# Query rows copied head by head into a zeroed tile by three queues, first weight groups loaded behind the inputs, and small inputs split early

## The chip, the cores and the metric

The kernel runs on all eight cores of one Trainium2 chip, with the same program on each. Core 2b+h computes half h of batch row b: 512 of its 1024 tokens as queries, all 1024 as keys. The cores don't exchange data. The metric is the device time in microseconds of the slowest core; times are medians of several runs.

## The reference

One transformer block with layer norms behind both sums, in f32:

```python
# attention: 4 x 1024 tokens of 256, 16 heads of 16
allowed = (bi[:, None] == bi[None, :]) | is_global[:, None] | is_global[None, :]   # blocks of 128; block 0 is global
qkv = x @ w_qkv.T + b_qkv
scores = jnp.einsum('bhqd,bhkd->bhqk', q * scale, k) + mask
out = jnp.einsum('bhqk,bhkd->bhqd', jax.nn.softmax(scores, axis=-1), v)
x = _layernorm(x + (out @ w_out.T + b_out))
# feed-forward: 64 routed experts (hidden 64, 8 of them weighted per token) and 2 shared ones (hidden 512)
probs = jax.nn.softmax(xf @ router_w + router_b, axis=-1)
tw, ti = jax.lax.top_k(probs, 8); tw = tw / jnp.sum(tw, axis=-1, keepdims=True)
routed = sum_e cw_e[:, None] * (jax.nn.silu(xf @ W1_e + B1_e) @ W2_e + B2_e)
x = _layernorm(x + routed + shared)
```

Every expert is computed for every token; experts outside a token's eight have weight 0.

## The kernel before

**Precision.** Products in f32 are made of f16 ones. A tensor is split into a high part (rounded to f16, by ScalarE) and a low part (the rest, by VectorE, a `scalar_tensor_tensor` that reads the raw tensor and the high part); high by high, high by low and low by high are accumulated in PSUM.

**Order of the work.** Each engine has its own list of instructions, written out by hand, and semaphores order the engines among each other. The stages are:

1. Inputs. SP loads `wa` (attention weights) and `xk` (tokens) in five DMAs (`s_in`); ScalarE's queue issues the bias rows and three small inputs (`rwraw`, `b2raw`, `bcol`, counted by `s_small`). `input_high` and `input_low` split them in steps; step `VALUE_STEP` is the value weights, step `OUT_STEP` those of the output projection.
2. Projections. Six PSUM tiles in the order `PROJECTIONS` (keys 0, keys 1, queries, for feature halves 0 and 1); `qk_high` on ScalarE and `qk_low` on VectorE evict each as a high and a low part. `s_qkh` and `s_qkl` count the parts, `evicted` says how many there are after each projection. The values follow (`half_values` on TensorE, `values` on ScalarE).
3. Stacks. 16 heads form four quads; a quad has two pairs of heads. A scores product contracts over 96 rows: three places of 32 rows (two heads of 16), which hold high, low and high keys (`ks`) against high, high and low queries (`qz`). The two heads of a pair share the key rows, and in the queries of head `e` the rows of the other head are zero. DMAs copy the parts from the projection's layout into the stacks, group by group (`STACK_GROUPS`: quad 0 pair 0; quad 0 pair 1; quad 1; quads 2 and 3). The zeros come from `hm`, a column of the scale or zero for each row: ScalarE and VectorE evict every query projection twice, once for each head. Rows 96 and 97 of `qz` hold a quad's row maxima (high and low part), which SP copies there once they are known.
4. Maxima and scores. TensorE computes scores once for their row maxima (`maxima`, 12 for each quad, VectorE reduces them in `maximum`, through a ring of PSUM banks), 24 of them, those of quads 0 and 1, ahead of the first real scores. `rows` (TensorE) and `max_rows` (VectorE) bring a quad's maxima into one row. `scores(0)` waits for them in `qz` (`s_row`). Then come `scores`, exponentials on ScalarE, `sum_values`, and for each quad `output_back`, `normalize` and `features`, the last two being VectorE's and TensorE's part of the attention's output.
5. Output projection, layer norm, router, and 40 chunks of the feed-forward products, 10 weight groups of four chunks each. GpSimd splits the first six groups (`split_group`, some 9 us each: four scalings L429, four high parts L432, four subtractions L435) during the attention, from two tiles `graw[0]` and `graw[1]`, and issues the load of group g+2 after group g. ScalarE and VectorE split the last four.

GpSimd's list begins with the constant rows of `ks`, the first part of the bias rows, the load of group 0, zeros in rows 96 to 127 of `qz`, the second part of the bias rows, `ident` (for transposes), the keys of groups 1 and 2, and the load of group 1. TensorE waits for `ident` (`s_pool`) ahead of the first maxima. The last weight step and the low parts of the small inputs stand in VectorE's ring list, behind the row maxima of the last quad.

## Time and profile before

| | us |
|---|---|
| median of three runs (lowest, highest) | 220.59 (219.92, 222.27) |
| the profiled execution | 218.38 |
| its span on the slowest core, core 2 | 216.6 |
| spans of the other cores | 204.1 to 209.2 |
| busy on core 2: TensorE, VectorE, ScalarE, GpSimd | 186.0, 129.0, 108.9, 77.9 |

The span runs from the first to the last instruction of a core; the execution is 1.8 us longer. All times inside the trace count from the span's start. TensorE's granted clock is given as a share of its full speed: 1.00 is the higher of two levels (2.4 GHz), 0.50 the lower (1.2 GHz). A share of DMA is the mean busy share of the core's 16 DMA engines in a stretch.

### The profile page before, as it was taken

The page shows a single profiled execution, that of the slowest core. Times are in us where ns is not written, and L with a number is a line of the kernel's source. Part 1 is how long each engine was busy: PE and PEld are TensorE (multiplying, and loading weights), DVE is VectorE, ACT ScalarE, POOL GpSimd, SP SyncE. Part 2 cuts the span into 40 slices and gives each one's busy share as a digit, 9 for nine tenths or more (in the row PEclk, how much of TensorE's full clock was granted, in tenths as well). Part 3 has the DMA queues.
Part 4 walks back from the last instruction along what each step waited for, and adds up shares of the span by engine and source line. Part 5 has one row for each costly group of instructions (what it writes and reads, how often), then busy time and mean ns, then how long its engine had stood idle before and what let it go on. Part 6 is the DMA issues. An engine that isn't in the chain of part 4 may idle for free.

```text
span 216.6 us, 4264 instructions; the slowest of 8 cores (204.1 to 216.6 us)
## 1 busy us (share of the span) xinstructions
PE 186.0 (86%) x1740; PEld 125.3 (58%) x1740; DVE 129.0 (60%) x254; ACT 108.9 (50%) x171; POOL 77.9 (36%) x100
## 2 busy tenths in 40 slices
PE   0399754939999469997999999999999999999990
PEld 0146533516665337585867666666666666666680
DVE  4486962947796950116475543669777844444474
ACT  0638110235767305246795745666668544444452
POOL 6299998989999999100000000000000000000000
PEclk9999996797999955599999999999999999999998
DMA  5926799952324050500000189992580800000002
GB/s 90 296 73 219 164 244 215 242 154 103 113 88 171 27 185 12 194 3 0 3 0 3 24 198 211 213 236 115 197 185 18 186 3 0 0 3 0 0 3 97
DMA packets 8155, 23.21 MB, mean 107 GB/s; under 512 B 1268, under 2 KB 2036, under 8 KB 6856
## 3 DMA queue, kind: packets, MB, share of 16 engines
q1 hardware_dynamic: 6304, 13.72, 26.9%
q0 software_dynamic: 1392, 8.98, 13.1%
q8 instruction: 14, 0.23, 0.5%
q10 hardware_dynamic: 440, 0.24, 0.4%
q14 instruction: 5, 0.04, 0.1%
HBM read 19.11 MB, written 0.66 MB: 91 GB/s over the span
## 4 chain that ended last, share of the span: by engine, by line
PE 75%; DMA 11%; DVE 8%; ACT 1%; SPq 1%; issue 1%; DVEq 0%; ACTq 0%
PE ps L889 50%; PE ps L1030 6%; PE ps L1056 5%; DMA qz<-xk 4%; PE ps L898 4%; DMA qz<-mrl 3%; DMA xk<-x_keys 3%; PE ps L983 2%; DVE rwl L634 2%; PE ps L1043 2%; DVE xk L629 1%; SPq L353 1%; PE ps L987 1%; PE ps L1195 1%; PE ps L1004 1%
## 5 line engine op out<-in xcount | busy, mean ns | idle before, releaser
L889 PE MATMUL ps<-gh,probs 128*128 128x256 f16 x320 | 54.3, 273 | 0.0
L889 PE MATMUL ps<-xh,gh 128*128 128x512 f16 (+1 forms) x172 | 47.8, 364 | 0.7 <-ACT xh L514 0.7
L545 ACT ACTIVATE wa<-ps,bcol 128x512 f32<-128x512 f32 x40 | 27.3, 686 | 34.5 <-PE ps L889 34.5
L889 PE MATMUL ps<-gl,probs 128*128 128x256 f16 x160 | 43.6, 273 | 0.0
L889 PEld LDWEIGHTS ps<-gh,probs 128*128 128x128 f16 x320 | 31.3, 98 | 11.3
L502 ACT ACTIVATE probs<-ps 128x1024 f32<-128x1024 f32 (+1 forms) x24 | 22.3, 952 | 25.5 <-PE ps L1043 14.2
L655 DVE TENSOR_REDUCE mx<-ps 128x2 f32<-128x512 f32 x32 | 20.4, 683 | 11.8 <-PE ps L983 11.7
L435 POOL TENSOR_TENSOR gl<-graw,gh 128x512 f16<-128x512 f32 x24 | 26.9, 1146 | 0.0
L889 PE MATMUL ps<-xh,gl 128*128 128x512 f16 (+1 forms) x86 | 24.3, 364 | 0.0
L889 PEld LDWEIGHTS ps<-xh,gh 128*128 128x128 f16 x172 | 16.6, 98 | 11.2 <-ACT xh L514 1.2
L775 DVE TENSOR_TENSOR probs<-xk,probs 128x512 f16<-128x512 f32 x32 | 21.9, 685 | 0.1
L556 ACT ACTIVATE probs<-xk 128x512 f16<-128x512 f32 x32 | 20.0, 624 | 2.8 <-DVE xk L770 2.8
L770 DVE TENSOR_TENSOR xk<-wa,qz 128x512 f32<-128x512 f32 x16 | 11.1, 692 | 14.4 <-ACT wa L545 14.4
L1030 PE MATMUL ps<-qz,ks 128*128 128x64 f16 (+2 forms) x176 | 16.4, 244 | 3.3 <-DMA qz<-mrl 3.3
L983 PE MATMUL ps<-ks,qz 128*128 128x256 f16 x64 | 12.4, 306 | 6.5 <-DMA qz<-xk 5.3
L889 PEld LDWEIGHTS ps<-gl,probs 128*128 128x128 f16 x160 | 15.7, 98 | 1.8
L432 POOL TENSOR_SCALAR gh<-graw 128x512 f16<-128x512 f32 x24 | 14.6, 629 | 0.0
L429 POOL TENSOR_SCALAR graw<-graw 128x512 f32<-128x512 f32 x24 | 14.1, 616 | 1.0 <-DMA graw<-w_ffn 0.9
L898 PE MATMUL ps<-xh,wah 128*128 128x512 f16 (+2 forms) x20 | 6.0, 345 | 9.0 <-ACT xh L452 9.0
L889 PEld LDWEIGHTS ps<-xh,gl 128*128 128x128 f16 x86 | 8.4, 98 | 8.9
L1030 PEld LDWEIGHTS ps<-qz,ks 128*128 128x128 f16 x176 | 10.2, 108 | 5.4 <-DMA qz<-mrl 3.5
L1056 PE MATMUL ps<-probs,vs 128*17 128x64 f32 (+2 forms) x352 | 13.3, 295 | 0.0
(155 smaller groups left out, 270.0 us busy)
## 6 DMA issues: line engine op xcount, KB each, us to landing
graw<-w_ffn POOLq DMA_DIRECT2D x8, 1024.0 KB, 5.2
qz<-gate_rows SPq DMA_DIRECT2D x8, 512.0 KB, 6.9
ks<-gate_rows SPq DMA_DIRECT2D x4, 512.0 KB, 15.1
graw<-w_ffn SPq DMA_DIRECT2D x2, 1024.0 KB, 5.5
xk<-x_keys SPq DMA_DIRECT2D x2, 512.0 KB, 8.1
qz<-xk SPq DMA_DIRECT2D x3, 256.0 KB, 10.2
wa<-w_attn SPq DMA_DIRECT2D x2, 256.0 KB, 6.7
wa<-w_attn SPq DMA_DIRECT2D x1, 512.0 KB, 10.2
```

Of the source, the lines that this page charges most:

```text
L432: pool.tensor_scalar(high[:, cols], src[:, cols], 1.0, 1.0, ALU.mult, ALU.mult).then_inc(s_split, 1)
L435: pool.tensor_tensor(low[:, cols], src[:, cols], high[:, cols], ALU.subtract).then_inc(s_split, 1)
L502: act.activation(probs[unit % 2][:, 2 * c:2 * c + 2, 0:w], ps[:, score_bank(n, 0):score_bank(n, 0) + 2, 0:w], ACT.Exp, scale=HD**-0.5 / SQ ...
L545: act.activation(hs[c % 4], ps[:, c % U_BANKS, :], ACT.Silu, bias=bcol[:, c:c + 1], scale=1.0 / (SX * SW)).then_inc(s_silu, 1)
L556: act.activation(hh[c % 4], hc[c % 4], ACT.Copy).then_inc(s_hh, 1)
L655: dve.reduce_max(dst, src, axis=AX.X).then_inc(s_free, 1)
L775: dve.tensor_tensor(hl[c % 4], hc[c % 4], hh[c % 4], ALU.subtract).then_inc(s_hl, 1)
L889: last = pe.matmul(dst, s, m, start=start and n == 0, stop=stop and n == len(terms) - 1, skip_group_check=skip)
L898: pe.matmul(ps[:, n, dst], (wah, wal)[a][:, k, col0:col0 + 128], (xh, xl)[b][:, k, tokens], start=start and k == 0 and a == b == 0, stop=F ...
L983: last = pe.matmul(ps[:, bank, 256 * (t % 2):256 * (t % 2) + 256], qz[:, q, c, e, TB * t:TB * t + TB], keys, start=True, stop=True)
L1030: last = pe.matmul(ps[:, score_bank(n, e), dst:dst + w], ks[:, q, c, TB * i:TB * i + TB], qz[:, q, c, e, src:src + w], start=q < NQ - 1 or ...
L1056: last = pe.matmul(ps[32 * g:32 * g + HD + 1, SUMS, dst:dst + w], vs[:, i, 4 * q + g, :], probs[unit % 2][:, g, src:src + w], start=u == 0 ...
```

## The change

- Queries. `qk_high` and `qk_low` evict a query projection once, unmasked, into `qh` and `ql`; `hm` is gone. VectorE zeroes the whole of `qz` behind its first memsets (`s_qzero`), GpSimd no longer zeroes rows 96 to 127. `stack_queries` copies the 16 rows of single heads, each a DMA for one head and one place: six DMAs for a group instead of three, each with a quarter of the bytes.
- Queues. SP issues the queries of group 0's first head and of groups 1 and 3, GpSimd those of group 0's second head, ScalarE those of group 2, behind `values(0)`.
- Weights. SP issues the loads of weight groups 0 and 1 right behind the inputs (`s_early`). GpSimd loads group 2 ahead of the subtractions of group 1 and group 3 behind them.
- Small inputs. `input_high(OUT_STEP)`, and the high and low parts of `rwraw` and `b2raw`, stand ahead of the first projection eviction on ScalarE and VectorE. `rwraw` and `b2raw` lie in the tile of the probabilities, the parts of `b2` in tiles of their own.
- GpSimd. `ident` comes right behind the constant rows of `ks`, and both parts of the bias rows directly one after the other.

The diff, without lines that only rename semaphores and places:

```diff
         gate = khf[:, 2 * NT * E:4 * NT * E].rearrange("p (t e) -> p t e", t=NT)
         xkf, waf = (w[:, :, :].rearrange("p k n -> p (k n)") for w in (xk, wa))
-        qmh, qml = (xkf.bitcast(f16)[:, 4 * Q * r:4 * Q * r + 4 * Q].rearrange("p (c e n) -> p c e n", c=2, e=2)
-                    for r in range(2))
+        qh, ql = (xkf.bitcast(f16)[:, 2 * Q * r:2 * Q * r + 2 * Q].rearrange("p (c n) -> p c n", c=2)
+                  for r in range(2))
         hc = [xkf[:, Q * r:Q * r + Q] for r in range(4)]
         hs = [waf[:, Q * r:Q * r + Q] for r in range(4)]
...
         y = probs[0][:, 2:4, :].rearrange("p g n -> p (g n)").rearrange("p (t d) -> p t d", t=NT)
-        rwraw, b2raw = sb("rwraw", [128, KD, E])[:, :, :], sb("b2raw", [128, D])[:, :]
+        rwraw = probs[0][:, 0, 0:KD * E].rearrange("p (k e) -> p k e", k=KD)
+        b2raw = probs[0][:, 1, 0:D]
         halves = probs[1][:, :, :].rearrange("p g n -> p (g n)").bitcast(f16)
         hh = [halves[:, Q * r:Q * r + Q] for r in range(4)]
...
                 for to, rows, quads, pair in stack_rows(group, places):
                     engine.dma_start(ks[to, quads, pair, :], part[rows, pair, :]).then_inc(signal, 16)
-        def stack_queries(engine, group, signal):
-            _, pairs = STACK_GROUPS[group]
+        def stack_queries(engine, group, signal, heads=(0, 1)):
+            quads, pairs = STACK_GROUPS[group]
+            q0, c0 = quads[0], pairs[0]
+            quad = slice(q0, q0 + 2) if len(quads) == 2 else q0
+            pair = slice(c0, c0 + 2) if len(pairs) == 2 else c0
             done = 3 * pairs[-1] + 2
-            for part, places, ready in ((qmh, (0, 1), s_qkh), (qml, (2,), s_qkl)):
+            for part, places, ready in ((qh, (0, 1), s_qkh), (ql, (2,), s_qkl)):
                 engine.wait_ge(ready, evicted[done])
-                for to, rows, quads, pair in stack_rows(group, places):
-                    engine.dma_start(qz[to, quads, pair, :, :], part[rows, pair, :, :]).then_inc(signal, 16)
+                for e in heads:
+                    first = 64 * (q0 // 2) + 32 * e
+                    rows = slice(first, first + 32) if len(quads) == 2 else slice(first + q0 % 2, first + 32, 2)
+                    for r in places:
+                        to = slice(PAIR * r + HD * e, PAIR * r + HD * e + HD)
+                        engine.dma_start(qz[to, quad, pair, e, :], part[rows, pair, :]).then_inc(signal, 16)
         @block.sync
...
         def _(sp):
             for n, (is_weight, k, cols) in enumerate(INPUT_LOADS):
                 dst, src = (wa, w_attn) if is_weight else (xk, x_keys)
                 sp.dma_start(dst[:, k, cols], src[:, k, cols]).then_inc(s_in[n], 16)
+            for g in range(2):
+                sp.dma_start(graw[g][:, :], w_ffn[g, :, :]).then_inc(s_early[g], 16)
             stack_keys(sp, 0, s_stk[0])
-            for group in range(len(STACK_GROUPS)):
-                if group == len(STACK_GROUPS) - 1:
-                    stack_keys(sp, group, s_stk[group])
-                stack_queries(sp, group, s_stk[group])
+            sp.wait_ge(s_qzero, 1)
+            stack_queries(sp, 0, s_stk[0], (0,))
+            stack_queries(sp, 1, s_stk[1])
+            stack_keys(sp, 3, s_stk[3])
+            stack_queries(sp, 3, s_stk[3])
             for q in range(NQ - 1):
                 sp.wait_ge(s_free, ring_index("rows", q) + 1)
...
             pool.memset(ks[KROWS:128, :, :, :].rearrange("p q c n -> p (q c n)").bitcast(f32), SROW_PAIR)\
                 .then_inc(s_pool, 1)
             pool.wait_ge(s_pool, 1)
+            pool.memset(ident[:, :], 0.0).then_inc(s_pool, 1)
+            pool.wait_ge(s_pool, 2)
+            pool.affine_select(out=ident[:, :], in_=ident[:, :], compare_op=ALU.not_equal, fill=1.0,
+                               base=0, pattern=[[-1, 128]], channel_multiplier=1).then_inc(s_pool, 1)
+            pool.wait_ge(s_pool, 3)
             pool.wait_ge(s_blo, 2 * 16)
             split_bias(slice(0, B_OUT), 0)
-            load_group(0)
-            pool.memset(qz[KROWS:128, :, :, :, :].rearrange("p q c e n -> p (q c e n)").bitcast(f32), 0.0)\
-                .then_inc(s_pool, 1)
-            pool.wait_ge(s_pool, 2)
             split_bias(slice(B_OUT, BW), 1)
-            pool.memset(ident[:, :], 0.0).then_inc(s_pool, 1)
-            pool.wait_ge(s_pool, 3)
-            pool.affine_select(out=ident[:, :], in_=ident[:, :], compare_op=ALU.not_equal, fill=1.0,
-                               base=0, pattern=[[-1, 128]], channel_multiplier=1).then_inc(s_pool, 1)
             def split_group(g):
                 src, high, low = graw[g % 2], gh[:, g, :], gl[:, g, :]
                 done = 3 * NP * g
-                pool.wait_ge(s_raw[g % 2], 16 * (g // 2 + 1))
+                if g < 2:
+                    pool.wait_ge(s_early[g], 16)
+                else:
+                    pool.wait_ge(s_raw[g % 2], 16 * (g // 2))
                 for cols in W_PIECES:
                     pool.tensor_scalar(src[:, cols], src[:, cols], SW, 1.0, ALU.mult, ALU.mult).then_inc(s_split, 1)
                 for n, cols in enumerate(W_PIECES):
                     pool.wait_ge(s_split, done + n + 1)
                     pool.tensor_scalar(high[:, cols], src[:, cols], 1.0, 1.0, ALU.mult, ALU.mult).then_inc(s_split, 1)
...
                 for n, cols in enumerate(W_PIECES):
+                    if g == 1 and n == 0:
+                        load_group(2)
                     pool.wait_ge(s_split, done + NP + n + 1)
                     pool.tensor_tensor(low[:, cols], src[:, cols], high[:, cols], ALU.subtract).then_inc(s_split, 1)
                 pool.wait_ge(s_split, done + 3 * NP)
-                if g + 2 < NG:
+                if g >= 1:
                     load_group(g + 2)
-            pool.wait_ge(s_pool, 4)
+            pool.wait_ge(s_pool, 3)
+            pool.wait_ge(s_qzero, 1)
+            stack_queries(pool, 0, s_key[0], (1,))
             for group in range(1, len(STACK_GROUPS) - 1):
                 stack_keys(pool, group, s_key[group])
-            load_group(1)
             for g in range(POOL_GROUPS):
                 split_group(g)
...
             def qk_high(n):
                 act.wait_ge(s_prj, n + 1)
                 is_key, c, h = PROJECTIONS[n]
-                if is_key:
-                    act.activation(kh[:, c, X_HALF[h]], ps[:, n, :], ACT.Copy, scale=SQ / (SX * SW)).then_inc(s_qkh, 1)
-                else:
-                    act.wait_ge(s_hm, 8)
-                    for e in range(2):
-                        act.activation(qmh[:, c, e, :], ps[:, n, :], ACT.Copy, scale=hm[:, e:e + 1]).then_inc(s_qkh, 1)
+                dst = kh[:, c, X_HALF[h]] if is_key else qh[:, c, :]
+                act.activation(dst, ps[:, n, :], ACT.Copy, scale=SQ / (SX * SW)).then_inc(s_qkh, 1)
             def values(n):
                 act.wait_ge(s_vals, n + 1)
...
             act.dma_start(rwraw, router_w).then_inc(s_small, 16)
             act.dma_start(b2raw, b2).then_inc(s_small, 16)
             act.dma_start(bcol[:, :], hidden_bias).then_inc(s_small, 16)
-            for step in range(VALUE_STEP + 1):
+            for step in range(OUT_STEP + 1):
                 input_high(step)
+            act.wait_ge(s_small, 3 * 16)
+            act.activation(rwh[:, :, :], rwraw, ACT.Copy, scale=SW).then_inc(s_smh, 1)
+            act.activation(b2h, b2raw, ACT.Copy, scale=SW).then_inc(s_smh, 1)
             for n in range(6):
                 qk_high(n)
-            for n in range(4):
+            values(0)
+            stack_queries(act, 2, s_stk[2])
+            for n in range(1, 4):
                 values(n)
-            input_high(OUT_STEP)
-            act.wait_ge(s_small, 3 * 16)
-            act.activation(rwh[:, :, :], rwraw, ACT.Copy, scale=SW).then_inc(s_smh, 1)
-            act.wait_ge(s_bstep, 6)
-            act.activation(b2h, b2raw, ACT.Copy, scale=SW).then_inc(s_smh, 1)
-            act.wait_ge(s_pool, 4)
+            act.wait_ge(s_pool, 3)
             act.activation(ident_sw, ident[:, :], ACT.Copy, scale=SW).then_inc(s_isw, 1)
             act.wait_ge(s_gx, 3)
             for row in (0, 32):
...
             dve.memset(braw[:, :], 0.0).then_inc(s_bzero, 1)
             dve.memset(ones[:, :], SX).then_inc(s_init, 1)
             dve.memset(ones_out[:, :], SC).then_inc(s_init, 1)
-            for row in range(0, 128, 32):
-                for e in range(2):
-                    dve.memset(hm[row:row + 32, e:e + 1], SQ / (SX * SW) * (row // 32 % 2 == e)).then_inc(s_hm, 1)
             dve.memset(gx[:, :, :, :], -3.0e38).then_inc(s_gx, 1)
             dve.memset(last_rows[:, :], 0.0).then_inc(s_gx, 1)
             dve.memset(row_pick[:, :], 0.0).then_inc(s_gx, 1)
...
                 dve.memset(eps[:, j:j + 1], value).then_inc(s_init, 1)
             dve.memset(vs[:, :, :, :].rearrange("p t h d -> p (t h) d")[:, :, HD:HD + 1], 1.0).then_inc(s_init, 1)
+            dve.memset(qz[:, :, :, :, :].rearrange("p q c e n -> p (q c e n)").bitcast(f32), 0.0).then_inc(s_qzero, 1)
             def input_low(step):
                 _, scale, raw, high, low = input_parts(step)
                 dve.wait_ge(s_high, step + 1)
...
             def qk_low(n):
                 is_key, c, h = PROJECTIONS[n]
-                if is_key:
-                    dve.wait_ge(s_qkh, evicted[n])
-                    dve.scalar_tensor_tensor(kl[:, c, X_HALF[h]], ps[:, n, :], SQ / (SX * SW), kh[:, c, X_HALF[h]],
-                                             ALU.mult, ALU.subtract).then_inc(s_qkl, 1)
-                else:
-                    dve.wait_ge(s_qkh, evicted[n])
-                    for e in range(2):
-                        dve.scalar_tensor_tensor(qml[:, c, e, :], ps[:, n, :], hm[:, e:e + 1], qmh[:, c, e, :],
-                                                 ALU.mult, ALU.subtract).then_inc(s_qkl, 1)
+                high, low = (w[:, c, X_HALF[h]] if is_key else w[:, c, :] for w in ((kh, kl) if is_key else (qh, ql)))
+                dve.wait_ge(s_qkh, n + 1)
+                dve.scalar_tensor_tensor(low, ps[:, n, :], SQ / (SX * SW), high, ALU.mult, ALU.subtract)\
+                    .then_inc(s_qkl, 1)
             def small_lows():
...
                 dve.scalar_tensor_tensor(b2l, b2raw, SW, b2h, ALU.mult, ALU.subtract)\
                     .then_inc(s_sml, 1)
-            for step in range(VALUE_STEP + 1):
+            for step in range(OUT_STEP + 1):
                 input_low(step)
+            small_lows()
             for n in range(6):
                 qk_low(n)
             dve.wait_ge(s_gx, 3)
...
                         half_values(j)
             values_after(0)
-            pe.wait_ge(s_pool, 4)
+            pe.wait_ge(s_pool, 3)
+            pe.wait_ge(s_qzero, 1)
             for n in range(NSTEPS + 2):
                 for r, (kind, q, m) in enumerate(ring_entries):
                     if ring_step[r] != n or r == LAST_ROWS:
```

VectorE's list behind the row maxima of the last quad, before (L663 to L669 are `max_rows`, L618 the last weight step, L634 and L636 the small inputs, L681 and L683 `normalize`):

```order
L663 TENSOR_REDUCE ps<-ps 16x64
L667 TENSOR_SCALAR last_rows<-ps 16x128
L669 SCALAR_TENSOR_TENSOR last_rows<-ps,last_rows 16x128
L618 SCALAR_TENSOR_TENSOR wal<-wa,wah 128x2x256
L634 SCALAR_TENSOR_TENSOR rwl<-rwraw,rwh 128x128
L636 SCALAR_TENSOR_TENSOR braw<-b2raw,braw 128x256
L681 RECIPROCAL rc<-ps 128x16
L683 TENSOR_TENSOR kl<-ps,rc 128x4x64
```

And in the changed kernel, at the same place:

```order
L667 TENSOR_REDUCE ps<-ps 16x64
L671 TENSOR_SCALAR last_rows<-ps 16x128
L673 SCALAR_TENSOR_TENSOR last_rows<-ps,last_rows 16x128
L684 RECIPROCAL rc<-ps 128x16
L686 TENSOR_TENSOR kl<-ps,rc 128x4x64
```

The three splits are gone from between `max_rows` and `normalize`. They now stand in VectorE's list of the input stage, behind the zeroing of `qz` and the other splits and ahead of the first low part of a projection (`kl`; queries are `xk<-ps`, in whose tile `qh` and `ql` lie). The changed kernel there:

```order
L621 MEMSET qz 128x4096
L626 SCALAR_TENSOR_TENSOR wal<-wa,wah 128x512
L626 SCALAR_TENSOR_TENSOR xl<-xk,xh 128x512 x2
L626 SCALAR_TENSOR_TENSOR wal<-wa,wah 128x512
L626 SCALAR_TENSOR_TENSOR xl<-xk,xh 128x512 x2
L626 SCALAR_TENSOR_TENSOR wal<-wa,wah 128x2x256 x2
L637 SCALAR_TENSOR_TENSOR rwl<-probs,rwh 128x128
L639 SCALAR_TENSOR_TENSOR b_low<-probs,b_high 128x256
L632 SCALAR_TENSOR_TENSOR kl<-ps,kh 128x512 x2
L632 SCALAR_TENSOR_TENSOR xk<-ps,xk 128x512
```

Before, the list went from one `wal<-wa,wah 128x2x256` to the projections, and each query projection took two operations. SP's list from the last input on, before (sizes are partitions x elements):

```order
L359 DMA wa<-w_attn 128x2x512
L344 DMA ks<-kh 32x1024 [waits qk_high]
L344 DMA ks<-kh 32x1024
L344 DMA ks<-kl 32x1024 [waits qk_low]
L353 DMA qz<-xk 32x1024 [waits qk_high]
L353 DMA qz<-xk 32x1024
L353 DMA qz<-xk 32x1024 [waits qk_low]
```

And in the changed kernel:

```order
L367 DMA wa<-w_attn 128x2x512
L369 DMA graw<-w_ffn 128x2048 x2
L345 DMA ks<-kh 32x1024 [waits qk_high]
L345 DMA ks<-kh 32x1024
L345 DMA ks<-kl 32x1024 [waits qk_low]
L361 DMA qz<-xk 16x512 [waits qk_high,queries_zeroed]
L361 DMA qz<-xk 16x512
L361 DMA qz<-xk 16x512 [waits qk_low]
```

Two weight loads of 1 MB stand in SP's queue ahead of the first keys, and a query copy has 16 partitions of 512 elements where it had 32 of 1024.

## Rows read from the trace of the kernel before

**Rows 1.** Spans of the cores

```profile
core 0: 205.0 us, clock 0.972
...
core 2: 216.6 us, clock 0.933
...
core 5: 209.2 us, clock 0.971
```

**Rows 2.** Chain of waits, core 2 (start us, us, what)

```profile
71.65 5.08 DVE rwl L634
...
97.34 0.39 ACT kh L522
```

**Rows 3.** Timeline of GpSimd, core 2 (start us, us, operation, count)

```profile
72.09 4.48 POOL L435 TENSOR_TENSOR gl<-graw,gh 128x512 f16<-128x512 f32 x4
```

**Rows 4.** Chain of waits, core 0

```profile
70.45 0.62 DVE rwl L634
71.06 0.75 DVE braw L636
...
85.78 0.39 ACT kh L522
```

**Rows 5.** Timeline of TensorE, core 0 (brackets: idle time before, and its releaser)

```profile
44.96 1.03 PE L1030 MATMUL ps<-qz,ks 128*128 128x512 f16 x2 [6.86 <-DMA qz<-mrl]
...
72.58 0.63 PE L1013 MATMUL ps<-ident,kl 128*128 128x128 f32 x4 [1.02 <-DVE kl L683]
```

**Rows 6.** Timeline of TensorE, core 5

```profile
27.23 0.60 PE L983 MATMUL ps<-ks,qz 128*128 128x256 f16 x4 [2.62 <-issue]
...
36.30 0.84 PE L983 MATMUL ps<-ks,qz 128*128 128x256 f16 x4 [1.97 <-DMA qz<-xk]
...
49.58 1.03 PE L1030 MATMUL ps<-qz,ks 128*128 128x512 f16 x2 [5.71 <-DMA qz<-mrl]
```

**Rows 7.** Chain of waits, core 5

```profile
3.13 3.44 ACTq L473
...
25.69 0.58 SPq L353
...
40.29 9.25 DMA qz<-mrl
```

**Rows 8.** Stretches of core 5 (from:to, us, engines' busy us, PEclk, DMA share, GB/s)

```profile
14.00:18.00 4.00, 4.00 (x27) 2.13 (x26) 3.98 (x3) 1.14 (x2) 3.82 (x3) 1.00 0.05 15
...
36.00:48.00 12.00, 7.06 (x55) 4.71 (x55) 7.64 (x15) 2.13 (x7) 9.90 (x15) 0.81 1.04 215
```

**Rows 9.** DMA issues, core 2 (count, KB each, median us to landing)

```profile
graw<-w_ffn POOLq DMA_DIRECT2D x8, 1024.0 KB, 5.2
...
qz<-xk SPq DMA_DIRECT2D x3, 256.0 KB, 10.2
```

**Rows 10.** Stretches of core 0, as in rows 8

```profile
47.00:50.00 3.00, 3.00 (x22) 2.05 (x20) 2.29 (x6) 1.42 (x3) 2.67 (x5) 0.50 0.30 60
51.00:52.00 1.00, 1.00 (x10) 0.11 (x2) 0.24 (x1) 0.99 (x1) 1.00 (x3) 1.00 1.09 459
```

**Rows 11.** Timeline of VectorE, core 5

```profile
1.09 1.18 DVE L602 MEMSET braw<- 128x1344 f32 x1 [1.09 <-PEq L1323]
...
10.91 0.69 DVE L618 SCALAR_TENSOR_TENSOR wal<-wa,wah 128x512 f16<-128x512 f32 x1 [7.01 <-ACT wah L452]
...
16.41 2.13 DVE L618 SCALAR_TENSOR_TENSOR wal<-wa,wah 128x512 f16<-128x512 f32 x1
19.36 0.69 DVE L624 SCALAR_TENSOR_TENSOR kl<-ps,kh 128x512 f16<-128x512 f32 x1 [0.83 <-ACT kh L458]
```

**Rows 12.** Timeline of ScalarE, core 5

```profile
18.73 0.60 ACT L458 ACTIVATE kh<-ps 128x512 f16<-128x512 f32 x1 [3.01 <-PE ps L914]
...
20.48 1.27 ACT L462 ACTIVATE xk<-ps,hm 128x512 f16<-128x512 f32 x2 [0.28 <-PE ps L914]
...
30.94 0.60 ACT L466 ACTIVATE vs<-ps 128x512 f32<-128x512 f32 x1 [5.70 <-PE ps L889]
```

20 lines of the change are left out of this document (8 added, 12 removed).

## The prediction

> **What bounds the kernel now.** I began with the spans of the eight cores, because the time is that of the slowest: core 2 needs 216.6 us, the seven others at most 209.2 (core 5) [rows 1]. So one core's mishap and a stage common to all have to be told apart. The launch took 218.38 us, 1.8 more than the span; the median of the three timed runs, 220.59, is another 2.2 higher.
>
> The mishap is in core 2's chain of waits. VectorE's L634, a split of 128 columns, takes 5.08 us there; the same step takes 0.62 on core 0 [rows 2, 4]. The reason stands on GpSimd: core 2's four L435 subtractions begin at 72.09 and run 4.48 us [rows 3]; L634, begun at 71.65, ends when they end. On core 0 the three splits were through by 71.8 (71.06 + 0.75), before its subtractions. Meanwhile TensorE stood, and afterwards ran at half the granted clock: from L634 to L522 core 2 needs 97.34 - 71.65 = 25.7 us, core 0 85.78 - 70.45 = 15.3. The mishap costs 10.4 us. All four times shown lie near 220, so I take it to befall some core in most runs.
>
> The common stage is the start. On core 0 TensorE stands 6.86 us before the first scores (44.96), on core 5 5.71 us (49.58), both for the copy of the row maxima into `qz` [rows 5, 6]. This copy holds only 4 KB, yet on core 5 it takes 9.25 us [rows 7], because the DMA engines are full (share 1.04 from 36 to 48 us) while they were empty (0.05) from 14 to 18 [rows 8]. From the first scores to the end both cores take 160 us (205.0 - 44.96; 209.2 - 49.58), so whatever is won before the scores goes through to the end.
>
> **The change, part by part.** *Late splits.* The last weight split and the two small ones (L618, L634, L636) leave VectorE's queue between the last row maxima and `normalize`. On core 2 that returns the 10.4 us. On an ordinary core TensorE waits 1.02 us at L1013 [rows 5]: -1.0. Behind them VectorE's operations of the attention have one operand in PSUM, so no pair of that kind meets there.
>
> *Query copies.* The copied bytes of `qz` fall from 1.57 MB (96 rows of 16 KB) to 0.79; keys stay at 1.57. ScalarE makes two query evictions instead of four, of 0.63 us each (1.27 for two [rows 12]), VectorE likewise. GpSimd loses its zeroing of `qz`, VectorE gets one of 4096 columns. From 1344 columns in 1.18 us that is 3.6 us, in its empty time until the first split at 10.9 [rows 11]; if that cover were gone it would cost up to 3.6.
>
> *Weights.* Groups 0 and 1 are issued behind the inputs and move while the engines are empty; group 2 moves out from between the stacks. Two loads leave the full stretch. One costs 5.2 us alone, or 2.3 at the 459 GB/s that a window with such a load reaches [rows 9, 10]. But they now stand ahead of the first key copies in SP's queue. Begun at 14 they are through between 18.6 (2.1 MB at 459) and 24.4 (twice 5.2); SP can issue the keys just before the third eviction, at 20.5 [rows 12]. That is 0 to 2 us of delay for the first maxima, which come some 2 us of copying later.
>
> *Early splits.* Three operations now stand ahead of the first projection eviction on ScalarE: a weight half (0.6) and two smaller ones. Core 5 has 3.01 us of idle time there [rows 12], which covers them if the small inputs have landed. On VectorE the three cost 0.7 + 0.6 + 0.75 = 2.1 us against 0.83 of idle time: 1.2 late, and up to 2.5 where GpSimd's bias splits, now back to back, hold them up as one held L618 (2.13 instead of 0.69) [rows 11]. The single query eviction gives 1.3 back. VectorE's third low part, which ends group 0, is between 0.1 earlier and 1.2 later. ScalarE's six copies of group 2 (0.58 each to issue [rows 7], 3.5 in all) lie in its 5.70 us of idle time between values 0 and 1 [rows 12].
>
> *Waits.* SP, GpSimd and TensorE now wait for the zeroed `qz`, long before they get there. ScalarE waits for VectorE's last low query ahead of the last two copies of group 2; values 1 to 3 queue behind that, in the same idle time.
>
> *Sum, on core 5, the slowest without the mishap.* First maxima: 27.2 as before (26 to 30 by the terms above). From there to the point where TensorE had only the row maxima to wait for (49.58 - 5.71 = 43.87) it took 16.6 us, of which 1.97 was a wait for group 2 [rows 6], now issued earlier by ScalarE: 14.7. The scores could start at 41.9. Do the row maxima land by then? Their copy was issued at 40.29, 13.1 us after the first maxima, 11.1 without the wait: 38.3. The copies and two loads, 5.2 MB, took from 20.5 to 49.5; 2.36 MB at that rate take 13.1, so the engines are clear near 34, or 38 if the weights push back the start by 4. Yes: the scores start at 42 instead of 49.6, -7.7. Without the idle stretch TensorE doesn't fall to the lower of its two levels, 1.2 of 2.4 GHz, which core 0 ran at (0.50) from 47 to 50 [rows 10]. Five us at half clock, from its first scores on, are worth 0 to 2.5: -1.5. So 209.2 - 7.7 - 1.0 - 1.5 = 199.0, and 1.8 outside the span: 200.8. This goes by the profiled execution. Its distance to the median, 2.2, came mostly from the mishap, and I add half: **202 us**.
>
> **Rivals.** *(a) Narrow copies.* A copy now writes 16 partitions instead of 32. For it: the 256 KB query copies take 10.2 us, so width or row size limits them more than bytes do, when 128 partitions move 1 MB in 5.2 [rows 9]. If half the width means half the rate, the query copies take as long as before, and only the two loads leave the full stretch: 29.0 - 4.6 = 24.4, the row maxima land near 45, TensorE waits 3 us, and the clock's 1.5 are lost too. 209.2 - 4.6 - 1.0 + 1.8 + 1.1 = 206.5. Against it: three queues now keep copies to different partitions in flight. The Trainium skill, SBUF — State Buffer, section Door 1: The DMA port swizzle, has the rule behind this: partitions 0 to 15 reach 4 of the 16 ports, 104 GB/s at 1 MiB, and 0 to 31 reach 8, 189 GB/s. By that the narrower copies save nothing; no row here shows a copy of 16 partitions.
>
> *(b) A later start.* Core 5's chain runs through ScalarE's issue of one small load, 3.44 us [rows 7]. Two more commands of SP at that time can hold up ScalarE's next loads as well, and the small inputs, landing late, then gate the first eviction. One more stall of that size: 202 + 3.4 = 205.4, and with as much again beyond the idle time, up to 208.
>
> *(c) The change doesn't end the mishap,* because VectorE meets GpSimd at another place: 202 + 10.4 = 212.4. Against it: the operations that were held in the trace are splits with both inputs in SBUF, and none is left in VectorE's queue beside the weight splits of the attention. The early ones can't meet a weight split, since GpSimd's first one stands behind its query copies, which wait for low parts that follow those splits.
>
> *(d) Slower.* The weights ahead of the keys choke the start. A launch over 222.8 needs the first maxima 21 us later, at 48, so the two loads would have to run at about 65 GB/s from 14 to 46; then some 224. The row on the full stretch, 215 GB/s in all [rows 8], speaks against it.
>
> *(e) Nothing changes:* what is won at the start is lost behind the row maxima of the second and third quad, whose copies now meet the loads of groups 2 to 4. For all 18 us to go, each would have to hold TensorE for 9, as long as the copy of the first quad took in all. About 220.
>
> The Trainium skill, DMA: Bandwidth & Descriptors, section Issuing engines are not separate DMA queues, says that several issuing engines save only issue time. The share of 1.04 agrees, and nothing in the sum is credited to the three queues but group 2's earlier issue; without that 1.97 the forecast would be 2 us higher.
>
> **How the numbers follow.** Forecast 202, chance 0.66; (a) 0.14; (b) 0.10; (c) 0.06; (d) 0.02; (e) 0.02. The low end takes the first maxima at 26 and the whole 2.5 us of clock: 209.2 - 8.9 - 1.0 - 2.5 = 196.8, without the half distance 198.6 in all, less 1.6 if every core starts as early as core 0 does against core 5: 197. The high end takes in (a) and (b): 208. Some 4 in 100 lie below, 12 above. About 1% either way is what a measurement of this kernel can tell from no change: faster 0.96, same 0.02, slower 0.02.
>
> **What would show it.** No VectorE operation over 2 us after 40 us, and no core 7 us behind its die. First scores between 40 and 43 on the slowest core, with under 1 us of wait for the row maxima and a granted clock near 1.0 behind them; DMA share high from 14 to 20 and falling before 36. A wait of 3 us or more for the row maxima is (a); a first projection after 13 us, or an eviction that waits for small inputs, is (b). The prediction is wrong if the first maxima start after 30 us, or if a core still falls 10 us behind.

## The result and the profile after

The changed kernel takes 205.8 us (median of four runs, 204.08 to 207.8), the kernel before 220.25 (219.56 to 222.27) beside it: a ratio of 0.930, 95% interval 0.921 to 0.940. The forecast was 202, range 197 to 208. Medians here hold all runs; ratios and their intervals leave out runs with one die at a lower clock and runs over 1.5% above the kernel's fastest, here the 207.8.

The profiled execution is the highest of the four (207.8). Its spans, against [rows 1]:

```profile
core 0: 201.4 us, clock 0.988
core 1: 206.0 us, clock 0.973
core 2: 202.8 us, clock 0.977
core 3: 199.2 us, clock 0.996
```

The 10 us outlier is gone; cores 4 to 7 lie at 200.0 to 201.7. Core 1 sets the time. Its chain of waits, to be held against [rows 7]:

```profile
3.13 2.75 ACTq L482
...
7.16 12.32 DMA bcol<-hidden_bias
...
20.15 1.26 DVE rwl L637
...
25.82 3.17 DMA qz<-xk
...
29.19 1.01 PE ps L983 x4
...
41.48 6.26 DMA qz<-mrl
```

A load of 20 KB (`bcol`, which nobody needs yet) stands on the chain for 12.3 us, since it travels beside the weights issued ahead of it (11.5 to 14.1 us on the eight cores, 6.3 to 9.3 before); then a query copy, and at last the row maxima copy still does. On core 0, where the projections were early, ScalarE shows the first of these alone:

```profile
18.51 0.31 ACT L488 ACTIVATE rwh<-probs 128x128 f16<-128x128 f32 x1 [3.89 <-DMA bcol<-hidden_bias]
18.73 0.40 ACT L489 ACTIVATE b_high<-probs 128x256 f16<-128x256 f32 x1
19.03 1.06 ACT L471 ACTIVATE kh<-ps 128x512 f16<-128x512 f32 x2
```

The first key eviction comes at 19.03; before it came at 15.49. TensorE's waits on core 1 (us in total, times, longest), which answer to [rows 5, 6]:

```profile
PE ps L983 <- DMA qz<-xk: 5.1, 1, 5.1
PE ps L1030 <- DMA qz<-mrl: 2.6, 1, 2.6
```

The wait has moved from the scores to the first maxima: 3.0 to 5.7 us on every core, and behind it the clock falls to its lower level on all cores but core 3. Core 1 waits at both places. Its stretches, columns as in [rows 8]:

```profile
28.00:32.00 4.00, 2.81 (x19) 2.31 (x20) 1.88 (x3) 0.00 (x0) 4.00 (x8) 0.50 0.53 116
32.00:36.00 4.00, 4.00 (x44) 3.01 (x41) 2.38 (x6) 0.60 (x1) 4.00 (x5) 0.71 1.03 161
36.00:40.00 4.00, 3.67 (x38) 2.21 (x36) 4.00 (x9) 0.60 (x1) 3.91 (x7) 1.00 1.08 123
```

The DMA engines are full (1.03, 1.08) until 40, but move 161 and 123 GB/s there, where [rows 8], with a weight load among the copies, showed 215. Yet it is not these copies that the row maxima of core 1 wait for: the engines stand idle when that copy is issued at 41.48.

```profile
41.00:42.00 1.00, 0.75 (x8) 0.34 (x7) 1.00 (x3) 0.00 (x0) 0.97 (x3) 1.00 0.00 0
42.00:43.00 1.00, 1.00 (x15) 0.71 (x12) 1.00 (x4) 0.00 (x0) 1.00 (x1) 1.00 0.02 4
```

Just ahead of it GpSimd issues the load of weight group 2, which the change has moved to this place:

```profile
41.32 0.62 POOL L407 DMA_DIRECT2D graw<-w_ffn  x1
```

The row maxima travel as two copies of 4 KB, a high and a low part. The one issued at 40.86, ahead of the load, moves from 42.0 to 42.3; the other, issued at 41.48 behind it, moves only from 45.6 to 46.9, behind most of the load, whose packets begin at 43.0. On the seven other cores the load was issued 1.4 to 2.4 us behind the second copy, and TensorE waits at most 0.4 us. The first scores start there at 40.0 to 42.6 (44.4 to 49.6 on the eight cores before) and at 47.8 on core 1. From there to the end it takes 158.2 to 161.2 us, no less than before (159.3 to 160.8 without core 2).

The mishap of [rows 2, 3] has a small heir on core 2, at the layer norm's shift `nmr`, two columns of SBUF against each other (VectorE, then GpSimd):

```profile
82.67 2.69 DVE L741 SCALAR_TENSOR_TENSOR nmr<-mv,rstd 128x1 f32<-128x1 f32 x1
```

```profile
80.86 4.48 POOL L447 TENSOR_TENSOR gl<-graw,gh 128x512 f16<-128x512 f32 x4
```

One element per partition takes 2.69 us (0.16 on the next tile), and ends where GpSimd's row of four subtractions ends, at 85.3. TensorE waits 2.6 us for what follows (L1147), and 0.3 to 1.1 us on five other cores; before, no core waited there.

### The profile page after: what moved, and what is told of

It is laid out like the page before. It is cut to its first block, busy times and chain, and to the rows that moved or that the text cites. A ratio compares the mean times of both kernels' runs of the same rounds, so it can differ in the third digit from the quotient of the medians.

```text
span 206.0 us, 4268 instructions; the slowest of 8 cores (199.2 to 206.0 us)
## 1 busy us (share of the span) xinstructions
PE 179.3 (87%) x1740; PEld 120.8 (59%) x1740; DVE 126.2 (61%) x245; ACT 107.0 (52%) x169; POOL 74.7 (36%) x100
## 4 chain that ended last, share of the span: by engine, by line
PE 75%; DMA 11%; DVE 7%; ACTq 2%; SPq 1%; issue 1%; ACT 1%; DVEq 0%
PE ps L889 54%; DMA bcol<-hidden_bias 6%; PE ps L1030 5%; PE ps L1056 5%; PE ps L983 3%; DMA qz<-mrl 3%; DVE mx L659 3%; DMA qz<-xk 2%; PE ps L1043 2%; PE ps L987 1%; ACTq L482 1%; SPq L361 1%; PE ps L1004 1%; PE ps L1196 1%; DVE rwl L637 1%
## 5 line engine op out<-in xcount | busy, mean ns | idle before, releaser
L889 PE MATMUL ps<-xh,gh 128*128 128x512 f16 (+1 forms) x172 | 47.8, 364 | 0.7 <-ACT xh L523 0.7
L511 ACT ACTIVATE probs<-ps 128x1024 f32<-128x1024 f32 (+1 forms) x24 | 22.4, 953 | 15.1 <-PE ps L1030 11.6
L770 DVE TENSOR_TENSOR xk<-wa,qz 128x512 f32<-128x512 f32 x16 | 11.1, 691 | 14.4 <-ACT wa L554 14.4
L1030 PE MATMUL ps<-qz,ks 128*128 128x64 f16 (+2 forms) x176 | 14.3, 225 | 2.6 <-DMA qz<-mrl 2.6
L439 POOL TENSOR_SCALAR graw<-graw 128x512 f32<-128x512 f32 x24 | 14.1, 615 | 1.4 <-DMA graw<-w_ffn 1.1
L442 POOL TENSOR_SCALAR gh<-graw 128x512 f16<-128x512 f32 x24 | 14.1, 609 | 0.0
L770 DVE TENSOR_TENSOR xk<-wa,ps 128x512 f32<-128x512 f32 x8 | 5.5, 687 | 11.9 <-PE ps L1196 11.9
L475 ACT ACTIVATE vs<-ps 128x512 f32<-128x512 f32 x4 | 2.4, 597 | 18.4 <-PE ps L889 18.4
```

The costliest lines, as they stand in the source:

```text
L439: pool.tensor_scalar(src[:, cols], src[:, cols], SW, 1.0, ALU.mult, ALU.mult).then_inc(s_split, 1)
L442: pool.tensor_scalar(high[:, cols], src[:, cols], 1.0, 1.0, ALU.mult, ALU.mult).then_inc(s_split, 1)
L511: act.activation(probs[unit % 2][:, 2 * c:2 * c + 2, 0:w], ps[:, score_bank(n, 0):score_bank(n, 0) + 2, 0:w], ACT.Exp, scale=HD**-0.5 / SQ ...
L770: dve.tensor_tensor(hc[c % 4], hs[c % 4], gates, ALU.mult).then_inc(s_hc, 1)
L889: last = pe.matmul(dst, s, m, start=start and n == 0, stop=stop and n == len(terms) - 1, skip_group_check=skip)
L1030: last = pe.matmul(ps[:, score_bank(n, e), dst:dst + w], ks[:, q, c, TB * i:TB * i + TB], qz[:, q, c, e, src:src + w], start=q < NQ - 1 or ...
```

## The experiments

Twelve kernels in three groups; each group ran on one chip, beside the kernel before: 221.81 (216.16 to 224.19), 221.71 (220.7 to 223.01) and 221.97 (217.08 to 223.1), seven runs each. **Theory:** the small inputs, behind the weights, hold up the start, and the mishap is VectorE starving behind rows of subtractions. **Rivals:** the copies themselves set the start (their issue, or their narrow form); the stall has another cause.

### First group: the parts of the change

**own_bcol.**

```diff
-            act.dma_start(bcol[:, :], hidden_bias).then_inc(s_small, 16)
+            act.dma_start(bcol[:, :], hidden_bias).then_inc(s_bcol, 16)
-            act.wait_ge(s_small, 3 * 16)
+            act.wait_ge(s_small, 2 * 16)
```

> The changed kernel, but the hidden bias is counted on its own semaphore, so the first evictions wait for two small inputs instead of three. Theory (the small inputs behind 2 MB of weights gate the first eviction): on core 0 the second small input landed at 15.5 us and the third at 18.5, so the first key eviction moves from 19.0 to about 16, the first maxima from 26 to 23 or 24, the first scores to about 39.5, and the time falls by 2 to 3 us to about 203. Rival (the query copies, issued one after another by three queues, set the first maxima): the evictions start earlier, but the first maxima stay at 25 to 26, and the time stays within 1 us of the changed kernel's 205.8.

Measured: 206.33 (205.52 to 207.16). First evictions came at 15.5 to 18.6 instead of 16.5 to 20.0 (medians of the cores 16.8 and 18.7), yet the first maxima, at 23.9 to 27.0, have the same median, 25.9 against 26.0. Counted from the first projection, which began later here, the median core gains 0.9. Core 3 evicted at 15.53 and still waited:

```profile
25.75 0.58 PE L985 MATMUL ps<-ks,qz 128*128 128x256 f16 x2 [5.12 <-DMA qz<-xk]
```

The rival holds: the small inputs are on the chain, but the copies stand right behind them.

**weights_after_small.**

```diff
+            sp.wait_ge(s_small, 3 * 16)
             for g in range(2):
                 sp.dma_start(graw[g][:, :], w_ffn[g, :, :]).then_inc(s_early[g], 16)
```

> The changed kernel, but the sync engine waits for the three small inputs before it issues weight groups 0 and 1. Theory: the small inputs land near 10 us as they could in the kernel before, the first eviction comes at 15.5 to 16.5 (then the projections set it), the weights still move ahead of most stack copies, and the time is about 202.5 to 203.5. Rival (weights in flight while keys and queries are copied are what delays the first maxima): the weights now end later, near 20 us, the first maxima stay at 26 or come later, and the time is 206 or more.

Measured: 207.28 (206.85 to 208.96). The small inputs landed at 11.8 to 15.1, not near 10, and the evictions, at 15.3 to 18.3, no longer waited for them. On core 4 the weights were issued only at 14.64, and TensorE waited until 29.30 for the first copies, 6.5 us, with the DMA share at 1.05 from 24 to 28:

```profile
PE ps L984 <- DMA qz<-xk: 6.5, 1, 6.5
```

The rival again: later weights meet the copies.

**no_early_weights.**

```diff
-            for g in range(2):
-                sp.dma_start(graw[g][:, :], w_ffn[g, :, :]).then_inc(s_early[g], 16)
             split_bias(slice(0, B_OUT), 0)
+            load_group(0)
             split_bias(slice(B_OUT, BW), 1)
...
+            load_group(1)
             for g in range(POOL_GROUPS):
```

> The changed kernel with the weight loads of the kernel before (groups 0, 1 and 2 at their old places on GpSimd's queue). Theory: the first eviction is back at about 15.5 us and the first maxima at 22 to 23.5, but the loads lie among the stack copies again and the first quad's row maxima wait for them by 1 to 3 us: 204 to 207, about as fast as the changed kernel. Rival (the early weights bring most of the gain at the start): first scores at 44 or later on most cores, 208 to 210.

Measured: 208.74 (208.07 to 209.22), first scores at 44.2 to 49.1: the rival's numbers. On core 3 the chain of waits shows where the loads do harm, at the second pair of the first quad:

```profile
25.18 11.14 DMA qz<-xk
...
36.38 1.03 PE ps L978 x4
```

11.1 us for that copy, issued 0.3 us behind the load of group 1, against 3.1 in the changed kernel on the same core. Against the two medians of the changed kernel, 205.8 and 206.11 on other chips, the early weights are worth 2.6 to 2.9.

**before_early_splits.**

```diff
-            for step in range(VALUE_STEP + 1):
+            for step in range(OUT_STEP + 1):
                 input_low(step)
+            small_lows()
...
-                    if q == NQ - 1:
-                        input_low(OUT_STEP)
-                        small_lows()
```

(ScalarE's high parts move likewise.)

> The kernel before with only the early splits of the output projection's weights and the small inputs. Theory (the late splits meet GpSimd's subtractions on some core in most runs, at 10 us): that is gone, the start stays as it was, and the time falls to 209 to 211. Rival (the stall only moves to the next VectorE operation with both inputs in SBUF, the layer norm's shift): 213 or more, and a VectorE operation of over 4 us near 85 us on the slowest core.

Measured: 212.61 (210.97 to 213.56), against 221.81. In the 21 runs of the kernel before, 72 of 168 core spans were over 212.5, at least one in each run; here none of 32 was, and the profile shows no single VectorE operation over 1 us between 55 and 120. From the first scores to the end it takes 157.1 to 158.9. The start is as it was, with waits for the row maxima of up to 12.5 us. So the theory of the mishap stands, and the parts come out as: splits -9.2; query copies, with their queues and GpSimd's new order, which no run takes apart, 212.61 to 208.74 = -3.9; early weights the rest.

### Second group: holding back and interleaving

**after_again** is the changed kernel unchanged, as a yardstick.

> The changed kernel once more, beside the next three on the same chip: 204 to 207 us. On most cores the first key eviction waits for the small inputs (18 to 19 us), and if a core meets GpSimd's subtractions with the layer norm's shift near 82 us, that shift ends when the last subtraction ends.

Measured: 206.11 (205.43 to 207.01). On core 1 the shift `nmr` took 2.84 us at 81.20, on three others 1.09 to 1.18, on the rest under 1.

**splits_in_gap.**

```diff
-            for step in range(OUT_STEP + 1):
+            for step in range(VALUE_STEP + 1):
                 input_low(step)
-            small_lows()
             for n in range(6):
                 qk_low(n)
+            input_low(OUT_STEP)
+            small_lows()
```

(On ScalarE the high parts come behind `values(0)`.)

> The changed kernel, but the output projection's weights and the small inputs are split behind the six projection evictions, in the time in which ScalarE and VectorE wait for the first row maxima, and not ahead of them. Theory (the early splits, waiting for small inputs behind the weights and then standing ahead of the first low parts, delay the first maxima by 2 to 4 us): the first eviction comes with the projection (15 to 17 us), the first maxima at 22.5 to 24.5, the first scores at 38 to 40, and the time is 202 to 204. Rival (the copies that share the DMA engines with the weights, and SP's issuing, set the first maxima): earlier evictions, but first maxima at 25 to 26 and a time within 1 us of the changed kernel.

Measured: 205.08 (203.39 to 206.83). Evictions at 15.1 to 18.9 (17.6 to 21.1 in the yardstick), first maxima at 23.0 to 27.1 (24.2 to 29.8), first scores at 39.2 to 46.2 (40.1 to 44.9). From the first projection to the first maxima the median core needs 15.8 us instead of 17.1. Of these 1.3 the time shows 1.0, which the runs don't separate from none; on two cores a wait for the row maxima (2.3 and 1.5 us) came in its place.

**splits_in_gap_pieces** and **before_pieces** change GpSimd alone, the one on top of splits_in_gap, the other in the kernel before:

```diff
-                for cols in W_PIECES:
+                for n, cols in enumerate(W_PIECES):
                     pool.tensor_scalar(src[:, cols], src[:, cols], SW, 1.0, ALU.mult, ALU.mult).then_inc(s_split, 1)
-                for n, cols in enumerate(W_PIECES):
-                    pool.wait_ge(s_split, done + n + 1)
+                    pool.wait_ge(s_split, done + 3 * n + 1)
...
-                for n, cols in enumerate(W_PIECES):
-                    pool.wait_ge(s_split, done + NP + n + 1)
+                    pool.wait_ge(s_split, done + 3 * n + 2)
```

In splits_in_gap_pieces the load of group 2 moves as well: it is issued ahead of the third piece of group 1.

> The same, and GpSimd splits each weight group piece by piece (scale, high, low) instead of four scalings, four high parts and four subtractions in a row. Theory (a VectorE operation with both inputs in SBUF that meets GpSimd's subtractions ends only when the row of them ends): no VectorE operation near the layer norm takes over 1.3 us, and the slowest core gains 0 to 2 us against the previous kernel. Rival (any busy stretch of GpSimd holds VectorE): holds of 2 us or more remain, or more VectorE operations are slowed, and the time is equal or worse by up to 2 us, as GpSimd now needs longer for its groups.

> The kernel before, with GpSimd's weight groups split piece by piece as above, and nothing else changed. Theory (the 10 us mishap is the late splits held until a row of four subtractions ends): a held split now ends after one subtraction of 1.1 us, so no core falls 10 us behind, and the time is 210 to 213. Rival (the splits starve behind any GpSimd work, or the half clock has another cause): a core still loses 7 us or more and the time stays at 217 to 224.

Measured: before_pieces 212.77 (211.79 to 213.91; ratio 0.962, 0.953 to 0.972), no core over 212.1. The late splits are where they were, and on core 0 they meet a subtraction again, but are let go after one (VectorE, then GpSimd):

```profile
73.73 1.68 DVE L616 SCALAR_TENSOR_TENSOR wal<-wa,wah 128x512 f16<-128x512 f32 x1
75.33 0.69 DVE L632 SCALAR_TENSOR_TENSOR rwl<-rwraw,rwh 128x128 f16<-128x128 f32 x1
```

```profile
73.70 1.16 POOL L433 TENSOR_TENSOR gl<-graw,gh 128x512 f16<-128x512 f32 x1
```

This is the cause shown from the other side: the length of the row of subtractions sets the length of the hold. (Behind each subtraction there now stands a wait and a scaling; which of the two lets VectorE go is not taken apart.) splits_in_gap_pieces took 205.54 (204.52 to 208.34), no better than splits_in_gap, although seven of its eight profiled cores ended at 196.5 to 199.3 (198.6 to 203.5 without the pieces) and needed 157.3 to 158.0 from the first scores on. The eighth set the time:

```profile
core 6: 196.5 us, clock 1.000
core 7: 203.4 us, clock 0.992
```

There ScalarE spent 5.3 us on issuing three small loads before its first split, and the projections began at 11.02 (8.2 to 9.7 elsewhere).

### Third group: issue, order and form of the copies

**small_by_pool** moves the three small loads from ScalarE's queue to GpSimd's (`act.dma_start(rwraw, ...)` and two more become `pool.dma_start`), on top of splits_in_gap_pieces; **queries_before_low_keys** adds:

```diff
-            stack_keys(sp, 0, s_stk[0])
             sp.wait_ge(s_qzero, 1)
-            stack_queries(sp, 0, s_stk[0], (0,))
+            for which in ((0,), (1,)):
+                stack_keys(sp, 0, s_stk[0], which)
+                stack_queries(sp, 0, s_stk[0], (0,), which)
```

(`which` picks high or low parts.)

> Splits in the gap and GpSimd's groups piece by piece, and the three small inputs are issued by GpSimd, idle then, instead of ScalarE. Theory (a late core is late because ScalarE, in front of its first split, is held by issuing the small inputs: 5.3 us on the slowest core of that kernel, 2.5 on the fastest): ScalarE's table load and first split come at 4 to 8 us on every core, no core's first projection is later than 9.5 us, and the slowest span falls from 203.4 to 199 to 201, the time to 201 to 203. Rival (the late core's inputs themselves land late, since its DMA engines move only 90 to 120 GB/s from 4 to 10 us): ScalarE is free earlier but waits for tokens and weights, the first projection of the latest core stays near 11, and the time stays at 204 to 206.

> The same, and SP issues the high query copies of the first group ahead of its low key copy. Theory (SP's place in line sets the first maxima: the high queries are ready about 1 us before the low keys): first maxima 0.5 to 1.2 us earlier, time 0.3 to 1 us under the previous kernel's. Rival (the copies' own travel time and the low parts set it): no difference.

Measured: the first projections now start at 7.6 to 9.6 on all sixteen profiled cores, as the theory had it, but the times are 206.88 (204.61 to 207.92, and one run of 230.34) and 203.99 (200.45 to 208.09), so the 201 to 203 of small_by_pool was missed. The theory of queries_before_low_keys isn't borne out: its first maxima, at 23.6 to 25.9, come no earlier than the 22.5 to 25.8 of small_by_pool. In their profiles 15 of 16 cores end at 196.5 to 199.6. The sixteenth, core 7 of small_by_pool, ends at 206.0. GpSimd's issue of a weight group and the chain of waits there:

```profile
57.09 0.60 POOL L407 DMA_DIRECT2D graw<-w_ffn  x1 [0.30 <-POOL gl L448]
```

```profile
46.90 6.25 DMA qz<-mrl
...
58.52 6.16 DMA qz<-mrl
...
64.72 0.60 PE ps L1030 x2
```

The 4 KB of the next quads' row maxima are issued 1.0 and 1.4 us behind a 1 MB load and land behind it, twice; TensorE waits 3.7 us, and the clock behind it is 0.50 from 66 to 68. On core 3 the copy went out at 55.37, 1 us ahead of the load, and nothing waited. This race picks the slowest core in that profile.

It is the race that core 1 of the changed kernel lost at the first quad. Six profiles show kernels with the load of group 2 at that place and all three queues: the changed one (twice), own_bcol, weights_after_small, splits_in_gap and half_columns (below). In them the load was issued ahead of the copy on 13 of 48 cores, and on 12 of these TensorE waits 1.3 to 3.2 us for it before the first scores; on the 35 others at most 1.1. The slowest core is one of the twelve in five of the six. No run fixed the order, and a core that starts late is also more likely to lose, so how much of its lateness is the race alone is not shown. Whether the slow cores of runs without a profile (203 to 206) are the same is open.

**one_query_queue.**

```diff
-            stack_queries(sp, 0, s_stk[0], (0,))
+            stack_queries(sp, 0, s_stk[0])
             stack_queries(sp, 1, s_stk[1])
+            stack_queries(sp, 2, s_stk[2])
```

(and the calls of GpSimd and ScalarE are gone.)

> The changed kernel with all query copies issued by SP, none by GpSimd and ScalarE. Theory (the other two queues save issuing time, about 0.6 us for each copy): the first maxima come 1.8 us later (three copies more in SP's queue), the third group's queries 3.6 us later still, and the time is 207 to 209. Rival (the DMA engines are the bound, who issues doesn't matter): within 1 us of 206.

Measured: 211.3 (210.89 to 213.0), beyond the theory's price. Core 5, columns as above:

```profile
28.00:32.00 4.00, 1.74 (x12) 1.47 (x13) 1.04 (x2) 0.00 (x0) 4.00 (x7) 0.50 0.22 51
32.00:36.00 4.00, 4.00 (x40) 2.95 (x38) 2.56 (x5) 0.52 (x1) 3.91 (x5) 0.66 0.18 50
```

The DMA engines idle (0.22, 0.18) while SP issues copies until 42.5, so the row maxima get out late, at 43.17, and meet the last copies and the load of group 2, issued at 40.62. On all eight cores that load is now 2.3 to 3.9 us ahead of them, and TensorE waits 3.3 to 4.8 us. The Trainium skill, DMA: Bandwidth & Descriptors, section Issuing engines are not separate DMA queues, says several issuing engines save only the time of issuing, "usually small relative to the DMA itself". That it is the time of issuing which they save agrees with the idle engines. Small it isn't here: 0.6 us for each copy, one behind the other; with what the late copies then meet, one queue costs 5 us against the 206.11 of the yardstick.

**half_columns.**

```diff
-                        engine.dma_start(qz[to, quad, pair, e, :], part[rows, pair, :]).then_inc(signal, 16)
+                        engine.dma_start(qz[to, quad, pair, e, 0:Q // 2], part[rows, pair, 0:Q // 2]).then_inc(signal, 16)
```

> The changed kernel, but each query copy takes only the first 256 of 512 columns, so half of the queries stay zero: the same partitions and the same number of rows, half the bytes. Theory (the time of a narrow copy goes by its bytes): the 64 KB copies (4.9 us) fall to 2.5 to 3, the DMA share between 32 and 40 us falls well under 1, the row maxima land in 2 to 3 us, and the time is 203 to 204.5. Rival (it goes by the number of rows or the width of 16 partitions, whatever their length): the copies take as long, the share stays near 1, and the time is 205 to 207.

Measured: 206.75 (205.26 to 207.22), the rival's time. From issue to landing the largest copies take 3.9 us with half the bytes (4.9 with all), SP's 16 KB ones, now of 8 KB, 3.7 (3.4). On core 3:

```profile
qz<-xk SPq DMA_DIRECT2D x6, 32.0 KB, 3.9
```

```profile
28.00:32.00 4.00, 4.00 (x36) 2.92 (x34) 3.41 (x6) 0.00 (x0) 4.00 (x6) 0.57 0.59 109
32.00:36.00 4.00, 3.87 (x49) 2.77 (x47) 3.14 (x7) 0.81 (x2) 3.91 (x6) 1.00 1.07 123
36.00:40.00 4.00, 3.45 (x36) 2.16 (x36) 3.93 (x9) 0.38 (x1) 3.97 (x8) 1.00 0.13 19
```

The same stretches of that core in the changed kernel:

```profile
28.00:32.00 4.00, 3.66 (x47) 2.77 (x45) 3.07 (x7) 0.60 (x1) 4.00 (x5) 1.00 0.94 151
32.00:36.00 4.00, 3.57 (x38) 2.21 (x36) 3.93 (x10) 0.60 (x1) 3.91 (x6) 1.00 1.05 122
36.00:40.00 4.00, 3.24 (x31) 1.71 (x30) 4.00 (x8) 1.11 (x4) 3.97 (x7) 1.00 0.45 63
```

From 28 to 40 the engines are busy for 7.2 us (share times time) instead of 9.8, a quarter less. The keys still travel whole, so the bytes moved (GB/s times time) also fall by only a quarter, from 1.34 to 1.00 MB. The trace's DMA records, summed for each core, separate the two: the query copies hold the 16 engines for 5.0 to 5.1 us in the changed kernel and for 2.5 to 2.6 here, the keys for 8.5 to 8.8 in both. At this width, then, the engines' time goes by bytes, as the theory had it. What doesn't follow is the time of the kernel. It hangs on the start, where the travel of the first copies is no shorter, and on the slowest core, 7, where the row maxima go out 0.16 us behind the load of group 2 and TensorE waits 2.5 us.

The width has its price too. In the kernel before, as far as the order in the queues tells queries from keys, the query copies, twice as many bytes on 32 partitions, hold the engines for 7.0 to 8.9 us. Half the bytes thus saved some third of that. All copies together take 13.4 to 13.9 us, before 13.5 to 16.4.

## Why the prediction came out as it did

By the profiled slowest core, forecast 199.0, measured 206.0. The four pieces of the difference:

| step of the sum | forecast | measured, core 1 |
|---|---|---|
| first maxima | 27.2 (26 to 30) | 29.19: +2.0 |
| from there until only the row maxima are missing | 14.7 | 45.16 - 29.19 = 16.0: +1.3 |
| wait for the row maxima | 0 | 2.62: +2.6 |
| first scores to the end | 159.6 - 1.0 - 1.5 = 157.1 | 158.2: +1.1 |

- *The mishap.* Right, and the larger part of the gain: splits alone bring 9.2, and both ways of ending the hold (early splits, short rows) take all cores under 212.5. Wrong was that no operation of that kind remained in VectorE's queue: `nmr` has both inputs in SBUF and was held 2.69 us on core 2, rival (c) at a quarter of its price. The Trainium skill, SBUF — State Buffer, section SBUF: two separate sides, tells of a port pair that VectorE's operations with two SBUF inputs and GpSimd's share as an exclusive lock held for a whole instruction; the traces agree with the lock, but the hold lasts for the row of four (4.5 us), not for one.
- *"Do the row maxima land by then? [...] Yes".* This step failed on the slowest core, and with it the term that put the wait at nothing. The price by bytes was near: 13.1 us of the engines for the copies, measured 13.4 to 13.9. The engines were clear later than the forecast's 34, at 36.7 to 40.5, because the copies come in over 17.3 to 18.2 us and don't keep them full. But core 1's copy was issued behind that, at 41.48, and still took 6.26 us: the load of group 2 had gone out 0.16 us ahead of it. The prediction moved that load "out from between the stacks" and let loads meet row maxima only at later quads, in rival (e).
- *Rival (a).* Its 206.5 lies close to the median, but by luck. It had the query copies take as long as before; they took 5.0 to 5.1 us of the engines instead of 7.0 to 8.9. Its wait of 3 us came on core 1 alone, from the load.
- *First maxima.* At 29.19 on the slowest core, 2.0 late: the projections began at 10.85, the small inputs let the evictions begin at 20.02, and the copies took until 29. From there on the lower clock, 0.50 from 28 to 32, falls into the second piece; how much of its 1.3 it makes is not shown.
- *Early splits.* "If the small inputs have landed" was the condition, and it failed: they landed at 16 to 19.5, behind weights that I had let pass as harmless there. That is rival (b), in part; but taking it away (own_bcol, splits_in_gap) brought 0 to 1 us, as the copies stood behind it.
- *The clock.* The 1.5 us were credited because the idle stretch ahead of the scores would go. On seven cores it went, but an idle stretch came ahead of the first maxima, and the half clock with it on six of them; core 1 has both (0.50 from 28 to 32, and again for 3.4 us from 48 on).
- *The issuing queues.* I credited them with 1.97 at most; one_query_queue puts them at 5, the late row maxima's meeting with the load included.
- *First scores to the end.* The seven cores with hardly a wait and with the full clock behind it need 159.1 to 161.2 us, as before: the 1.0 and 1.5 don't show. In their place stand the holds at the layer norm (waits of 0.3 to 2.6 us on six cores, none before) and rival (e) at a small scale, waits for later quads' row maxima (0.8 to 2.9 us in all on six cores). In splits_in_gap_pieces, where seven cores have next to nothing of either, they need 157.3 to 158.0, close to the forecast's 157.1.

So the time lies within the range, but the forecast's path to 199.0 was not the one taken: the mishap went as foreseen, the slowest core's start did not.

## What to carry to other kernels

Before a load is moved into idle DMA time, look up every small transfer issued near it and who waits for that transfer or for their common semaphore; then see in the trace, core by core, which of the two goes out first. Keep two prices of a copy apart: what it takes of the engines, which bytes gave well here at a given width, and the time from issue to landing, which half the bytes left nearly the same for the small ones. Count the issuing time per queue. When the slowest of eight cores sets the time, a mishap that a typical core escapes is worth a search through all cores' spans of several runs; breaking up GpSimd's rows of subtractions ended VectorE's long holds.

## What was not expected

A VectorE operation of one element per partition was held 2.69 us, not by one GpSimd instruction but by a row of them. Small transfers issued behind large ones land with them: 20 KB in 12.3 us, 4 KB in 6.3, while the 4 KB issued 0.6 us earlier, ahead of the load, had moved within 1.5 us.

With the hold ended the typical core reaches 196.5 to 199.6 us, but the time stays at 204 to 207, since in most runs one core falls 4 to 8 us behind it; of the two such cores profiled, one began its projections late (11.02) and the other was decided by the order of DMA issues 1.0 and 1.4 us apart, the race that the slowest core of the changed kernel had lost by 0.16 us. The kernel queries_before_low_keys had runs of 200.45 and 202.35, below every run of the changed kernel, and two of 205.63 and 208.09; that it is faster is not shown.
